# Local similarities in a pipelined convolution stage: the next image's input, its norms and the next round's first rows are loaded elsewhere and at other times

## The chip, the cores and the metric

The kernel runs on one core of one Trainium2 chip. The metric is the device time of one execution in microseconds (us). A core has TensorE (PE), VectorE (DVE), ScalarE (ACT), GpSimd (POOL) and SyncE (SP), each with an instruction queue of its own, and 16 DMA engines. SP issues DMAs in the kernel before.

## The reference, cut to what matters

The network has four parts on `x` of shape (32, 32, 56, 56). The change touches the second, which compares each pixel with its 5 x 5 neighbourhood:

```python
patches = _extract_patches(x)                    # 25 shifted copies, zero padded
dot = jnp.einsum('bchw,bckhw->bkhw', x, patches)
norm_x = jnp.sqrt(jnp.sum(x * x, axis=1))
norm_p = jnp.sqrt(jnp.sum(patches * patches, axis=1))
sim = dot / jnp.maximum(norm_x[:, None] * norm_p, EPS)
likelihood = (sim + 1.0) * 0.5
weight = likelihood * spatial_weight[None, :, None, None]
out = jnp.einsum('bckhw,bkhw->bchw', patches, weight)
```

Each part is applied as `x + part(groupnorm(x))`, with every channel of every image normalised by itself; the first part (a DCT) and the third (a gate per channel) frame this one. The fourth part, with sorting networks and attention, takes the later stages and is not touched.

## The kernel before, in words

The stage of the local similarities handles eight tiles of 128 partitions (4 images x 32 channels, 3136 pixels each) in ten rounds. A round has up to three parts, for three different tiles. *Start* (`a_start_vector`, `a_start_scalar`) loads tile `start` into `xt[1 - k]`, adds the DCT rows `yt`, normalises it, computes norms of all pixels and the similarities for 12 taps (the other 12 are the same values shifted, the centre is the thirteenth) and writes them to `simd` in DRAM. *Taps* (`a_vector`) runs over 26 steps: 2 halves of the image x 13 taps (`NS`); in each step DVE multiplies the normalised image with the broadcast similarity rows (two instructions, lines 681 and 685), and PE adds the result into PSUM with a diagonal matrix per tap (lines 736 and 740). *End* (`a_end_vector`) computes the gate of the tile before, stores the image (`x3d`) and a padded normalised image (`xpad`). Rounds 2 to 7 have all three parts, round 0 only start, round 1 start and taps, round 8 taps and end, round 9 only end. Each engine does its share of the other parts between the steps: `beside(n)` on DVE, the `if n == ...` branches on PE and SP.

The similarity rows come through three buffers `sbuf`, one per step in turn. SP loads step n with four broadcast DMAs (`s_load`, line 507) once step n - 3 is done (`a_g`). `g1` and `g2` are double buffered: step n waits for PE's accumulation n - 2 (`a_acc`). `read_half` (line 695) adds a finished half from PSUM to the image, at step 13 and after step 25.

The norms: ScalarE squares the normalised image into `rnc`, 56 small matmuls (line 765) sum over channels, DVE computes reciprocal roots, two transposes (line 776) turn them. `rn_sync` on SP writes them to DRAM (`rnd`) and reads them back in 24 copies of four rows each into `rnc` and `sim` (lines 519, 520), so that line 666 can multiply the norms of a pixel with those of its neighbour. `similarity(h)` (line 639) multiplies this with the dots of half h, which PE sums in six batches (`dots`, line 749) from DVE's products (`batch`, line 631). `sim_sync` stores the similarities.

At a round's end every engine drains, SP clears the stage's semaphores and lets all go (`close_round`, lines 260 to 267). All of SP's work in a round stands in one order in `a_sync` (line 531): row loads by step, `end_out` at n = 8, `x_in` at n = 9, which waits for the store of the previous image in the same buffer and for `a_xp`, `xp_out` at n = 11, `rn_sync` at n = 19, and after the loop the similarities.

Of the kernel before, what the change touches and what calls it, by code (L numbers as in the profile page):

```python
# [16 lines left out]
N = H * W  # L17
P = 128
TB = P // C
# [174 lines left out]
def program(nc, x, wdct_t, keep, ident_in, same_batch, same_head, shifts, sw, gate_w, temp,  # L194
# [4 lines left out]
    with ctx:  # L199
# [213 lines left out]
        def setup_tensor(pe):  # L413
# [18 lines left out]
            for g in range(NG):  # L432
# [8 lines left out]
                for n, (a, b) in enumerate(mm):  # L441
# [17 lines left out]
                  a_rnl, a_sst, a_pr, a_dot, a_sh, a_g, a_acc, a_half, *a_ld, a_yv, a_yc, a_e, a_x3, a_xp]  # L459
        a_init_done, a_tail = sem("a_init", early), sem("a_tail", early)  # L460
# [40 lines left out]
        def s_load(sp, par, n):  # L501

            h, m, _ = step(n)
            skip = 0 if h else R1 * W
            src = simd[par, m, :, HN * h - R1 * W + skip:HN * h + HN]
            for b in range(TB):
                sp.dma_start(sbuf[n % 3][C * b:C * b + C, skip:],
                             src[b].unsqueeze(0).to_broadcast([C, HN + R1 * W - skip])).then_inc(a_ld[n % 3], 16)

        def rn_sync(sp, par):  # L510

            sp.wait_ge(a_rt, 2)
            sp.dma_start(rnd[0:TB * N].rearrange("(r n) -> r n", n=TC), nrt).then_inc(a_rnw, 16)
            sp.dma_start(simd[1 - par, NH].rearrange("b (k n) -> (b k) n", n=TC), ntt).then_inc(a_rnw, 16)
            sp.wait_ge(a_rnw, 32)
            images = rnd[0:TB * N].rearrange("(b n) -> b n", n=N)
            for m, (dh, dw) in enumerate(HALF_TAPS):
                at = C * (m // NT3) + TB * (m % NT3)
                sp.dma_start(rnc[at:at + TB, :], images).then_inc(a_rnl, 16)
                sp.dma_start(sim[at:at + TB, :],  # L520
                             rnd[W * dh + dw:W * dh + dw + TB * N].rearrange("(b n) -> b n", n=N)).then_inc(a_rnl, 16)

        def sim_sync(sp, par):

            for h in range(2):
                sp.wait_ge(a_sh, h + 1)
                for j in range(NJ):
                    sp.dma_start(simd[1 - par, NT3 * j:NT3 * j + NT3, :, HN * h:HN * h + HN].rearrange("t b n -> (t b) n"),
                                 sim[C * j:C * j + ROWS_J, HN * h:HN * h + HN]).then_inc(a_sst, 16)
# [91 lines left out]
        def a_start_vector(chain, o, n):  # L621

            dve, link, x = chain.dve, chain.link, xt[o]
# [19 lines left out]
            if n == 10:  # L643
                dve.wait_ge(a_x, 16)
                dve.wait_ge(a_y, 16 * TB)
                link(nc.vector.tensor_tensor(x, x, yt, ALU.add))
            if n == 11:
                chain.moments(x)
            if n == 12:
                chain.normalise(xi[o], x).then_inc(a_norm, 1)  # L650
                dve.wait_ge(a_norm, 1)
            if n in (13, 14):
                batch(n - 13)
            if n == 15:
                dve.wait_ge(a_nrm, 1)
                link(nc.vector.tensor_scalar_max(nr, nr, 1e-18))
                link(nc.vector.reciprocal(nr, nr))
                newton(link, nr, n2, nt)
                link(nc.vector.tensor_tensor(nt, nr, nr, ALU.mult))
                nc.vector.scalar_tensor_tensor(out=nt, in0=nt, scalar=1e8, in1=n2, op0=ALU.min,  # L660
                                               op1=ALU.mult).then_inc(a_nt, 1)
            if n == 16:
                batch(2)
            if n == 20:
                dve.wait_ge(a_rnl, 16 * 2 * NH)
                link(nc.vector.tensor_tensor(sim, rnc, sim, ALU.mult))
                similarity(0)
            if n in (21, 22, 23):
                batch(n - 18)
            if n == 25:  # L670
                similarity(1)

        def a_vector(dve, k, beside):

            def weighted(n):
                h, m, (dh, dw) = step(n)
                r, s, out_ = HH * h + R1, sbuf[n % 3], n % 2
                dve.wait_ge(a_ld[n % 3], 16 * TB * (n // 3 + 1))
# [31 lines left out]
        def a_end_scalar(act):  # L710
            a_root_scalar(act, 1)
            act.wait_ge(a_yc, 1)
            nc.scalar.activation(small[:, 13:14], gatep, ACT.Exp, scale=-1.0).then_inc(a_e, 1)
            a_root_scalar(act, 2)

        def a_start_scalar(act, o, norms):
            a_root_scalar(act, norms + 1)
            act.wait_ge(a_norm, 1)
            nc.scalar.activation(img3(rnc), xi[o], ACT.Square).then_inc(a_sq, 1)
            act.wait_ge(a_n2, 1)  # L720
            nc.scalar.activation(n2, n2p, ACT.Copy).then_inc(a_n2e, 1)
            act.wait_ge(a_n2e, 1)
            nc.scalar.activation(nr, n2, ACT.Sqrt).then_inc(a_nrm, 1)
            act.wait_ge(a_tp, 1)
            for v, p in ((nrt, turnp[0]), (ntt, turnp[1])):
                nc.scalar.activation(v, p, ACT.Copy).then_inc(a_rt, 1)

        def a_tensor(pe, taps, ends, starts):
# [25 lines left out]
            for n in range(2 * NS):  # L754
# [6 lines left out]
                if starts:  # L761
                    if n == 13:
                        pe.wait_ge(a_sq, 1)
                        for i in range(NB):
                            last = nc.tensor.matmul(n2p.rearrange("p (b k) -> p b k", b=TB)[:, :, i],
                                                    rnc[:, TC * i:TC * i + TC], ones4[:, 0::C], start=True, stop=True)
                        last.then_inc(a_n2, 1)
                        pe.wait_ge(a_n2e, 1)
                        dots(0)
                    if n == 14:  # L770
                        dots(1)
                    if n == 16:
# [6 lines left out]
                    if n in (21, 22, 23):  # L779
                        if n == 21:  # L780
                            pe.wait_ge(a_sh, 1)
                        dots(n - 18)
# [17 lines left out]
        def a_round_scalar(act, k, ends, starts):  # L800
            if ends:
                a_end_scalar(act)
            if starts:
                a_start_scalar(act, 1 - k, 2 if ends else 0)
            end_round(act, "act")

        def a_round_vector(dve, k, ends, starts, taps=True):
            steps = Chain(dve)

            def beside(n):  # L810
                if ends and n > 1:
# [4 lines left out]
            if ends:  # L816
                for n in range(2):
                    a_end_vector(steps, 1 - k, n)
# [988 lines left out]
        def _(sp):  # L1807
# [5 lines left out]
            close_round(sp, a_sems)  # L1813
            a_sync(sp, None, 1, 0)
            close_round(sp, a_sems)
            with sp.Fori(0, (T - 2) // 2) as i:
                for k in (1, 0):
                    a_sync(sp, i * 2 + 1 - k, i * 2 + 3 - k, k)
                    close_round(sp, a_sems)
            a_sync(sp, T - 2, None, (T - 1) % 2)  # L1820
            close_round(sp, a_sems)
            a_sync(sp, T - 1, None, T % 2, taps=False)
# [191 lines left out]
```

## Time and profile before

| what | value |
|---|---|
| median of 3 runs | 15142.0 us (15140.57 to 15142.44) |
| profiled execution: time, span | 15131.19 us, 15129.3 us |
| busy over the span: DVE, ACT, PE, POOL | 91%, 47%, 45%, 40% |
| stage of the local similarities | about 211 to 2160 us |
| mean granted TensorE clock over the span | 0.712 |

The granted clock is given as a share of 2.4 GHz: 1.00 is that level and 0.50 is 1.2 GHz. The time of the profiled execution is 1.9 us more than its span and 10.8 us less than the median of the runs. Busy shares over the whole span say little of this stage, since the sorting stages behind it are the longer part.

### The profile page before, as it was taken

Reading aid. Unit: us, or ns where it says so; the run is one execution under the profiler, and the core shown is the slowest. Engines: PE = TensorE matmul, PEld = TensorE weight load, DVE = VectorE, ACT = ScalarE, POOL = GpSimd, SP = SyncE. Lnnn points to the kernel's source line nnn. Section 1 sums busy time; section 2 is a strip of 40 time slices with the busy share of each in tenths; the row PEclk is TensorE's granted clock in tenths of the full one; section 3 lists DMA queues with packets and bytes.
Section 4 is the critical chain, followed back from the end, with each engine's and each line's share of the span. In section 5 each row is a group of like instructions: output and inputs, shape, how many; then the busy total and the mean of one; then the engine's idle time right before and its main releaser. Section 6 shows DMA issues by size and latency. Waiting matters only on the chain. (4 is left out here: it accounts for less than half of the span.)

```text
span 15129.3 us, 121619 instructions
## 1 busy us (share of the span) xinstructions
PE 6739.8 (45%) x42188; PEld 2753.7 (18%) x42188; DVE 13763.9 (91%) x8241; ACT 7104.4 (47%) x6587; POOL 6003.8 (40%) x4372
## 2 busy tenths in 40 slices
PE   4777744481025625714814723833732015433310
PEld 2443421120012211211201211211211002111100
DVE  4777778899999999999999999999999999989978
ACT  0000003355575565565565566566566555444443
POOL 0000000066666666666666666666666640000000
PEclk8888877795557857856956966966866557666655
DMA  1554553110001000100100100100100001221232
GB/s 33 123 134 109 131 118 76 55 43 13 12 12 35 27 12 30 32 12 30 31 12 26 36 12 23 38 12 12 45 17 12 33 29 53 84 66 54 77 76 66
DMA packets 343162, 699.24 MB, mean 46 GB/s; under 512 B 71581, under 2 KB 275582, under 8 KB 331702
## 3 DMA queue, kind: packets, MB, share of 16 engines
q1 hardware_dynamic: 342518, 691.17, 17.1%
q8 instruction: 342, 5.60, 0.2%
q14 instruction: 302, 2.47, 0.1%
HBM read 480.98 MB, written 209.95 MB: 46 GB/s over the span
## 5 line engine op out<-in xcount | busy, mean ns | idle before, releaser
L1183 DVE COPY_PREDICATED arena<-psum,arena 128x4096 f32<-128x4096 uint32 (+26 forms) x1456 | 4009.6, 2771 | 46.4 <-ACT psum L1143 45.8
L1190 DVE COPY_PREDICATED arena<-psum,arena 128x4096 f32<-128x4096 uint32 (+26 forms) x1456 | 3969.2, 2742 | 42.0
L1009 PE MATMUL psum<-arena,wt 128*32 128x448 f32 x31360 | 3224.9, 573 | 1239.5 <-DMA arena<-xpad 698.8
L1108 POOL TENSOR_TENSOR arena<-arena 128x1024 int32<-128x1024 int32 (+26 forms) x1456 | 2077.7, 1433 | 3061.6 <-DVE arena L1175 3058.2
L1094 POOL TENSOR_TENSOR arena<-arena 128x1024 bf16<-128x1024 f32 (+26 forms) x1456 | 1975.6, 1363 | 3284.0 <-SPq L267 3081.3
L1131 ACT ACTIVATE arena<-arena 128x4096 f32<-128x4096 f32 (+26 forms) x1456 | 3071.7, 2126 | 71.1 <-DVE arena L1190 38.0
L1151 ACT ACTIVATE masks<-psum 128x512 fp8e4<-128x512 f32 (+27 forms) x1256 | 923.6, 736 | 3563.6 <-DVE arena L1190 3562.5
L1100 POOL TENSOR_TENSOR arena<-arena 128x1024 int32<-128x1024 int32 (+26 forms) x1456 | 2006.1, 1384 | 0.0
L1009 PEld LDWEIGHTS psum<-arena,wt 128*32 128x32 f32 x31360 | 1039.5, 115 | 3427.5 <-issue 2326.4
L1399 PE MATMUL psum<-ident,arena 128*112 128x128 f32 x896 | 197.1, 386 | 2443.1 <-ACT arena L1318 1879.8
L1175 DVE TENSOR_TENSOR arena<-arena 128x1024 f32<-128x1024 f32 (+26 forms) x1456 | 1163.4, 812 | 100.4 <-POOL arena L1100 100.4
L1633 ACT ACTIVATE arena<-arena 128x2048 f32<-128x2048 f32 (+28 forms) x364 | 766.9, 2124 | 871.5 <-DVE arena L1666 869.7
L1668 DVE COPY_PREDICATED arena<-arena 128x2048 f32<-128x2048 uint8 (+28 forms) x364 | 974.2, 2693 | 75.4 <-ACT arena L1633 75.4
L1666 DVE COPY_PREDICATED arena<-arena 128x2048 f32<-128x2048 uint8 (+28 forms) x364 | 970.1, 2681 | 10.0
L1143 ACT ACTIVATE psum<-arena 128x512 f32<-128x512 bf16 (+10 forms) x1248 | 912.8, 731 | 0.0
L736 PE MATMUL psum<-arena 128*128 128x392 f32 x1664 | 657.3, 542 | 388.0 <-DVE arena L685 342.1
L1710 PE MATMUL psum<-masks,arena 128*128 128x512 fp8e4 (+3 forms) x992 | 325.9, 505 | 1103.6 <-DMA masks<-row_masks 633.2
L1443 PE MATMUL psum<-ident,arena 128*128 128x128 f32 x256 | 70.9, 432 | 1589.8 <-DVE arena L1377 1589.8
L681 DVE SCALAR_TENSOR_TENSOR arena<-arena 128x1568 f32<-128x1568 f32 x208 | 372.3, 1790 | 344.2 <-DMA arena<-simd 222.7
L1455 PE MATMUL psum<-arena 128*128 128x392 f32 x1024 | 573.5, 729 | 210.4 <-ACT arena L1310 78.8
L1399 PEld LDWEIGHTS psum<-ident,arena 128*112 128x112 f32 x896 | 155.3, 199 | 2499.6 <-ACT arena L1318 1890.5
L708 ACT ACTIVATE small<-small 128x1 f32<-128x1 f32 x24 | 4.9, 203 | 1287.8 <-DVE small L588 1287.8
(131 smaller groups left out, 7837.8 us busy)
## 6 DMA issues: line engine op xcount, KB each, us to landing
arena<-xpad SPq DMA_DIRECT2D x896, 108.5 KB, 2.3
arena<-simd SPq DMA_DIRECT2D x416, 210.0 KB, 4.3
arena<-simd SPq DMA_DIRECT2D x416, 196.0 KB, 4.4
xpad<-arena SPq DMA_DIRECT2D x8, 1924.0 KB, 14.6
arena<-in_x SPq DMA_DIRECT2D x8, 1568.0 KB, 7.3
x3d<-arena SPq DMA_DIRECT2D x8, 1568.0 KB, 5.3
prodd<-arena SPq DMA_DIRECT2D x8, 1568.0 KB, 5.1
arena<-prodd SPq DMA_DIRECT2D x8, 1568.0 KB, 14.0
```

The costliest lines, as they stand in the source:

```text
L1009: last = nc.tensor.matmul(psum[C * b:C * b + C, n % C_BANKS, 0:CROWS * W], wt[:, g, C * w:C * w + C], cx[i % 2][b][:, y0:y0 + CROWS, x0:x0 ...
L1094: last = nc.gpsimd.tensor_tensor(packed_view(dbuf, here, piece, 1), lo, hi, ALU.subtract)
L1100: last = nc.gpsimd.tensor_tensor(packed_view(stmp, here, piece, 1), lo, hi, ALU.add)
L1108: last = nc.gpsimd.tensor_tensor(hi, packed_view(stmp, here, piece, 1), lo, ALU.subtract)
L1131: last = nc.scalar.activation(packed_view(ptmp, here, piece, NP), pair_views(pay[b], piece, NP)[0], ACT.Copy)
L1143: nc.scalar.activation(pmask[:, at:at + n], dbuf[:, here:here + n], ACT.Relu).then_inc(d_mw[k], 1)
L1151: last = nc.scalar.activation(masks[:, q % 4, lo:hi].bitcast(mybir.dt.float8e4), pmask[:, at:at + hi - lo], ACT.Sign, saturate=False)
L1175: last = nc.vector.tensor_tensor(lo, lo, hi, ALU.min)
L1183: last = nc.vector.copy_predicated(lo, wide_mask(q, k, piece, here), hi)
L1190: last = nc.vector.copy_predicated(hi, wide_mask(q, k, piece, here), packed_view(ptmp, here, piece, NP))
L1666: last = nc.vector.copy_predicated(hi, mask, packed_view(utmp, here, piece, NP))
L1668: last = nc.vector.copy_predicated(lo, mask, hi)
```

## The change

The input of the next tile is loaded into `rnc` (free at that time) at the round's very start, normalised there between steps 3 and 5, and copied into `xt[1 - k]` by ScalarE later, when the stores of the previous tile allow it. The square goes into `sim`. All steps of the start part stand earlier (first batch of products at step 8 instead of 13, product of the norms at 16 instead of 20, last similarity at 22 instead of 25). The norms and the similarities are written and read by DMAs that ScalarE issues. The row loads of steps 0 to 2 of the next round are issued by SP before the round's close, on six semaphores of their own (`a_pre`), and so that the first three buffers come free in time, steps 24 and 25 use buffers 1 and 2 (`PLACE`). The end part's first two pieces move behind steps 0 and 1.

```diff
+        PLACE = [n % 3 for n in range(2 * NS - 2)] + [1, 2]
+        BEFORE = [max((m for m in range(n) if PLACE[m] == PLACE[n]), default=None) for n in range(2 * NS)]
+        TURN = [max(m for m in range(2 * NS) if PLACE[m] == i) for i in range(3)]
+        def load_of(k, n):
+            if n < 3:
+                return a_pre[k][n], 1
+            return a_ld[PLACE[n]], sum(PLACE[m] == PLACE[n] for m in range(3, n + 1))
...
-        def a_sync(sp, end, start, k, taps=True):
+        def a_sync(sp, end, start, k, taps=True, more=True):
...
-            def x_in():
-                if end is not None:
-                    sp.wait_ge(a_st3, 16)
-                    sp.wait_ge(a_xp, 1)
-                sp.dma_start(xt[1 - k], x_t[start]).then_inc(a_x, 16)
+            if start is not None:
+                sp.dma_start(rnc, x_t[start]).then_inc(a_x, 16)
                 for b in range(TB):
                     sp.dma_start(yt[C * b:C * b + 2, :], ydct_t[start, b]).then_inc(a_y, 16)
-
             for n in range(2 * NS):
-                if taps:
-                    if n >= 3:
-                        sp.wait_ge(a_g, n - 2)
+                if taps and n >= 3:
+                    sp.wait_ge(a_g, BEFORE[n] + 1)
                     s_load(sp, k, n)
                 if end is not None and n == 8:
                     end_out()
-                if start is not None and n == 9:
-                    x_in()
-                if end is not None and n == 11:
+                if end is not None and n == 10:
                     xp_out()
-                if start is not None and n == 19:
-                    rn_sync(sp, k)
+            if more:
+                if start is not None:
+                    sp.wait_ge(a_sst, 16 * 2 * NJ)
+                for n in range(3):
+                    if taps:
+                        sp.wait_ge(a_g, TURN[n] + 1)
+                    s_load(sp, 1 - k, n)
             if start is not None:
-                sim_sync(sp, k)
-                sp.wait_ge(a_sst, 16 * 2 * NJ)
                 sp.wait_ge(a_x, 16)
                 sp.wait_ge(a_y, 16 * TB)
...
-            if n == 10:
+            if n == 3:
                 dve.wait_ge(a_x, 16)
                 dve.wait_ge(a_y, 16 * TB)
-                link(nc.vector.tensor_tensor(x, x, yt, ALU.add))
-            if n == 11:
-                chain.moments(x)
-            if n == 12:
-                chain.normalise(xi[o], x).then_inc(a_norm, 1)
+                link(nc.vector.tensor_tensor(rnc, rnc, yt, ALU.add))
+            if n == 4:
+                chain.moments(rnc)
+            if n == 5:
+                chain.normalise(xi[o], rnc).then_inc(a_norm, 1)
                 dve.wait_ge(a_norm, 1)
-            if n in (13, 14):
-                batch(n - 13)
-            if n == 15:
+            if n in (8, 9):
+                batch(n - 8)
+            if n == 10:
                 dve.wait_ge(a_nrm, 1)
...
+            if n == 12:
+                batch(2)
             if n == 16:
-                batch(2)
-            if n == 20:
                 dve.wait_ge(a_rnl, 16 * 2 * NH)
                 link(nc.vector.tensor_tensor(sim, rnc, sim, ALU.mult))
                 similarity(0)
-            if n in (21, 22, 23):
-                batch(n - 18)
-            if n == 25:
+            if n in (17, 18):
+                batch(n - 14)
+            if n == 20:
+                batch(5)
+            if n == 22:
                 similarity(1)
...
+        def a_round_scalar(act, k, ends, starts):
+            if ends:
+                a_root_scalar(act, 1)
+                act.wait_ge(a_yc, 1)
+                nc.scalar.activation(small[:, 13:14], gatep, ACT.Exp, scale=-1.0).then_inc(a_e, 1)
+            if starts:
+                a_root_scalar(act, 2 if ends else 1)
+                act.wait_ge(a_norm, 1)
+                nc.scalar.activation(img3(sim), xi[1 - k], ACT.Square).then_inc(a_sq, 1)
+            if ends:
+                a_root_scalar(act, 3 if starts else 2)
+            if starts:
+                if ends:
+                    act.wait_ge(a_st3, 16)
+                    act.wait_ge(a_xp, 1)
+                nc.scalar.activation(xt[1 - k], rnc, ACT.Copy).then_inc(a_xc, 1)
...
+                rn_scalar(act, k)
+                sim_scalar(act, k)
+            end_round(act, "act")
```

`rn_scalar` and `sim_scalar` issue the same DMAs as `rn_sync` and `sim_sync` did, from ScalarE; `rn_scalar` also waits for `a_xc` ahead of the 24 copies. In `a_tensor` the 56 small matmuls move from n = 13 to 7, the dots from 13, 14, 16, 21, 22, 23 to 8, 9, 12, 17, 18, 20, and the transposes from 16 to 12. In `a_round_vector` the end part's pieces 0 and 1, which ran ahead of step 0, are called with the others. The closes also clear `a_xc` and the round's three `a_pre`.

## Rows read from the trace of the kernel before

**Rows 1.** Windows by round: first, one in the middle, full rounds' ends, round 8

```profile
core 0: us, PE busy (x) PEld busy (x) DVE busy (x) ACT busy (x) POOL busy (x), PEclk, DMA share, GB/s
354.08:576.86 222.78, 169.40 (x650) 91.88 (x650) 150.84 (x113) 4.05 (x6) 0.00 (x0) 0.88 0.50 114
576.86:807.74 230.88, 172.32 (x652) 92.80 (x652) 171.19 (x148) 7.20 (x11) 0.00 (x0) 0.87 0.51 125
807.74:1042.02 234.28, 171.30 (x652) 92.52 (x652) 171.20 (x148) 7.19 (x11) 0.00 (x0) 0.88 0.51 124
...
1738.11:1968.45 230.34, 175.03 (x652) 94.30 (x652) 171.27 (x147) 7.20 (x11) 0.00 (x0) 0.86 0.52 126
1968.45:2127.70 159.25, 137.92 (x402) 77.47 (x402) 111.58 (x93) 3.14 (x5) 0.00 (x0) 0.94 0.65 159
```

**Rows 2.** DVE in order of time, one full round: instructions after idle time

```profile
start us, us, engine line op out<-in xcount [idle before <-releaser]
807.74 3.78 DVE L585 BATCH_NORM_STATS2 stats<-arena 128x6 f32<-128x448 f32 x7 [2.27 <-SPq L267]
...
826.54 1.79 DVE L681 SCALAR_TENSOR_TENSOR arena<-arena 128x1568 f32<-128x1568 f32 x1 [4.55 <-PE psum L740]
...
877.54 1.79 DVE L681 SCALAR_TENSOR_TENSOR arena<-arena 128x1568 f32<-128x1568 f32 x1 [6.74 <-DMA arena<-simd]
...
922.46 6.90 DVE L631 TENSOR_TENSOR arena<-arena 128x1568 f32<-128x1568 f32 x4 [10.34 <-PE psum L749]
...
983.61 1.79 DVE L681 SCALAR_TENSOR_TENSOR arena<-arena 128x1568 f32<-128x1568 f32 x1 [25.16 <-DMA arena<-simd]
...
1042.02 1.15 DVE L585 BATCH_NORM_STATS2 stats<-arena 128x6 f32<-128x448 f32 x2 [5.28 <-issue]
```

**Rows 3.** DVE in the same round: steps, batch and a full pass

```profile
815.09 1.79 DVE L681 SCALAR_TENSOR_TENSOR arena<-arena 128x1568 f32<-128x1568 f32 x1
...
818.50 1.78 DVE L681 SCALAR_TENSOR_TENSOR arena<-arena 128x1568 f32<-128x1568 f32 x1
...
901.82 6.89 DVE L631 TENSOR_TENSOR arena<-arena 128x1568 f32<-128x1568 f32 x4
...
987.02 3.42 DVE L666 TENSOR_TENSOR arena<-arena 128x3136 f32<-128x3136 f32 x1
```

**Rows 4.** PE in order of time: small matmuls, dots, accumulations, cold and at full clock

```profile
908.90 7.76 PE L765 MATMUL psum<-arena 128*112 128x4 f32 x56
...
917.02 5.36 PE L749 MATMUL psum<-arena 128*32 128x392 f32 x32 [0.35 <-ACT arena L721]
...
929.41 2.84 PE L749 MATMUL psum<-arena 128*32 128x392 f32 x32 [1.57 <-DVE arena L631]
...
987.16 4.50 PE L736 MATMUL psum<-arena 128*128 128x392 f32 x8 [21.75 <-DVE arena L685]
991.50 2.80 PE L740 MATMUL psum<-arena 128*128 128x392 f32 x8
...
1054.63 4.89 PE L736 MATMUL psum<-arena 128*128 128x392 f32 x8 [19.91 <-DVE arena L685]
```

**Rows 5.** The norms' way: SP in a full round; round 0; its DMA share

```profile
949.25 0.30 SPq L513 DMA_DIRECT2D rnd<-arena  x1
...
277.80 0.32 SPq L513 DMA_DIRECT2D rnd<-arena  x1
...
304.40 3.43 DVE L666 TENSOR_TENSOR arena<-arena 128x3136 f32<-128x3136 f32 x1 [33.00 <-DMA arena<-rnd]
...
285.00:290.00 5.00, 0.00 (x0) 0.00 (x0) 0.00 (x0) 0.00 (x0) 0.00 (x0) 0.50 0.23 38
```

**Rows 6.** DMA issues by kind: KB, median us to landing; issue time of row loads

```profile
arena<-simd SPq DMA_DIRECT2D x416, 210.0 KB, 4.3
...
xpad<-arena SPq DMA_DIRECT2D x8, 1924.0 KB, 14.6
arena<-in_x SPq DMA_DIRECT2D x8, 1568.0 KB, 7.3
...
L507 SPq DMA_DIRECT2D arena<-simd x832: 302/421/1740, 354.1 to 2104.5; - x167
```

More of the change, by code:

```diff
@@ L459, in program @@
                   a_rnl, a_sst, a_pr, a_dot, a_sh, a_g, a_acc, a_half, *a_ld, a_yv, a_yc, a_e, a_x3, a_xp]
+        a_xc = sem("a_xc", early)
+        a_pre = [[sem(f"a_pre{k}{i}", early) for i in range(3)] for k in range(2)]
+        a_sems.append(a_xc)
         a_init_done, a_tail = sem("a_init", early), sem("a_tail", early)
@@ L503, in s_load @@
+        def s_load(sp, k, n):
             h, m, _ = step(n)
             skip = 0 if h else R1 * W
-            src = simd[par, m, :, HN * h - R1 * W + skip:HN * h + HN]
+            src = simd[k, m, :, HN * h - R1 * W + skip:HN * h + HN]
             for b in range(TB):
[L507 to L529, printed above, removed]
-        def a_sync(sp, end, start, k, taps=True):
+                sp.dma_start(sbuf[PLACE[n]][C * b:C * b + C, skip:],
+                             src[b].unsqueeze(0).to_broadcast([C, HN + R1 * W - skip])).then_inc(load_of(k, n)[0], 16)
@@ L621, in a_start_vector @@
         def a_start_vector(chain, o, n):
-            dve, link, x = chain.dve, chain.link, xt[o]
+            dve, link = chain.dve, chain.link
             def batch(q):
@@ L676, in weighted @@
                 h, m, (dh, dw) = step(n)
-                r, s, out_ = HH * h + R1, sbuf[n % 3], n % 2
-                dve.wait_ge(a_ld[n % 3], 16 * TB * (n // 3 + 1))
+                r, s, out_ = HH * h + R1, sbuf[PLACE[n]], n % 2
+                loaded, count = load_of(k, n)
+                dve.wait_ge(loaded, 16 * TB * count)
                 if n >= 2:
@@ L708, in a_root_scalar, with rn_scalar @@
             nc.scalar.activation(small[:, 3:4], small[:, 2:3], ACT.Sqrt).then_inc(a_sqo, 1)
[L710 to L726, printed above, removed]
+        def rn_scalar(act, k):
+            act.wait_ge(a_rt, 2)
+            act.dma_start(rnd[0:TB * N].rearrange("(r n) -> r n", n=TC), nrt).then_inc(a_rnw, 16)
+            act.dma_start(simd[1 - k, NH].rearrange("b (k n) -> (b k) n", n=TC), ntt).then_inc(a_rnw, 16)
+            act.wait_ge(a_rnw, 32)
+            act.wait_ge(a_xc, 1)
+            images = rnd[0:TB * N].rearrange("(b n) -> b n", n=N)
+            for m, (dh, dw) in enumerate(HALF_TAPS):
+                at = C * (m // NT3) + TB * (m % NT3)
+                act.dma_start(rnc[at:at + TB, :], images).then_inc(a_rnl, 16)
+                act.dma_start(sim[at:at + TB, :],
+                              rnd[W * dh + dw:W * dh + dw + TB * N].rearrange("(b n) -> b n", n=N)).then_inc(a_rnl, 16)
@@ new lines, in sim_scalar @@
+        def sim_scalar(act, k):
+            for h in range(2):
+                act.wait_ge(a_sh, h + 1)
+                for j in range(NJ):
+                    act.dma_start(simd[1 - k, NT3 * j:NT3 * j + NT3, :, HN * h:HN * h + HN].rearrange("t b n -> (t b) n"),
+                                  sim[C * j:C * j + ROWS_J, HN * h:HN * h + HN]).then_inc(a_sst, 16)
+            act.wait_ge(a_sst, 16 * 2 * NJ)
+        def a_round_scalar(act, k, ends, starts):
[14 more added lines that the diff above has]
+                nc.scalar.activation(xt[1 - k], rnc, ACT.Copy).then_inc(a_xc, 1)
+                act.wait_ge(a_n2, 1)
+                nc.scalar.activation(n2, n2p, ACT.Copy).then_inc(a_n2e, 1)
+                act.wait_ge(a_n2e, 1)
+                nc.scalar.activation(nr, n2, ACT.Sqrt).then_inc(a_nrm, 1)
+                act.wait_ge(a_tp, 1)
+                for v, p in ((nrt, turnp[0]), (ntt, turnp[1])):
+                    nc.scalar.activation(v, p, ACT.Copy).then_inc(a_rt, 1)
+                rn_scalar(act, k)
+                sim_scalar(act, k)
+            end_round(act, "act")
@@ L761, in a_tensor @@
                 if starts:
-                    if n == 13:
+                    if n == 7:
                         pe.wait_ge(a_sq, 1)
@@ L765, in a_tensor @@
                             last = nc.tensor.matmul(n2p.rearrange("p (b k) -> p b k", b=TB)[:, :, i],
-                                                    rnc[:, TC * i:TC * i + TC], ones4[:, 0::C], start=True, stop=True)
+                                                    sim[:, TC * i:TC * i + TC], ones4[:, 0::C], start=True, stop=True)
                         last.then_inc(a_n2, 1)
                         pe.wait_ge(a_n2e, 1)
[L769 to L772, printed above, removed]
+                    if n in (8, 9):
+                        dots(n - 8)
+                    if n == 12:
                         dots(2)
@@ L778, in a_tensor @@
                         pe.wait_ge(a_rt, 2)
[L779 to L782, printed above, removed]
+                    if n == 17:
+                        pe.wait_ge(a_sh, 1)
+                    if n in (17, 18):
+                        dots(n - 14)
+                    if n == 20:
+                        dots(5)
         def a_init(dve):
@@ L798, in a_init_sync @@
             sp.wait_ge(a_tail, 16)
[L800 to L805, printed above, removed]
         def a_round_vector(dve, k, ends, starts, taps=True):
@@ L810, in beside @@
             def beside(n):
-                if ends and n > 1:
+                if ends:
                     a_end_vector(steps, 1 - k, n)
@@ L814, in beside @@
                     a_start_vector(steps, 1 - k, n)
-            if ends:
-                for n in range(2):
-                    a_end_vector(steps, 1 - k, n)
             if taps:
@@ L1812, in _ @@
             a_sync(sp, None, 0, 1, taps=False)
-            close_round(sp, a_sems)
+            close_round(sp, a_sems + a_pre[1])
             a_sync(sp, None, 1, 0)
-            close_round(sp, a_sems)
+            close_round(sp, a_sems + a_pre[0])
             with sp.Fori(0, (T - 2) // 2) as i:
@@ L1818, in _ @@
                     a_sync(sp, i * 2 + 1 - k, i * 2 + 3 - k, k)
[L1819 to L1822, printed above, removed]
+                    close_round(sp, a_sems + a_pre[k])
+            a_sync(sp, T - 2, None, (T - 1) % 2, more=False)
+            close_round(sp, a_sems + a_pre[(T - 1) % 2])
+            a_sync(sp, T - 1, None, T % 2, taps=False, more=False)
             close_round(sp, a_sems)
```

1 line of the change is left out of this document (removed).

## Prediction

> **What bounds the kernel now.** I read the page first, for the slices: VectorE (DVE) is the busiest engine all through, but in the stage with the local similarities (from about 200 to 2160 us) it is busy only seven to eight tenths, and TensorE (PE) hardly less. The windows by round come next: six full rounds follow each other, 231.9 us each in the mean (six, from 576.86 to 1968.45), and in the one shown DVE is busy 171.2 of 234.3 us and PE 171.3 us [rows 1]. So neither engine is saturated; each waits for the other or for data, 63 us of a round. The list of DVE's instructions in order of time then says where DVE stood still [rows 2]: 4.55 us at step 2 for PE, 6.74 us at step 10 for a row load, 10.34 us before the second batch of products for the dots, 25.16 us at step 20 for a row load, and 2.3 or 6.9 us (5.28 us, then more at the first instructions) at a round's close; the rest are waits for PE below 5 us. The reader is to see that the two waits for loads come where the SP queue did something else first: the input behind two waits (line 541), and the norms (line 510).
>
> **What the 25 us are.** SP wrote the norms at 949.25 [rows 5]. 24 copies of four rows each follow in the same queue, and the loads of steps 20 and 21 stand behind them. In round 0, where no row loads run, the norms leave at 277.80 and the product of line 666 starts at 304.40: 26.6 us, and over 285 to 290 only 0.23 of the 16 DMA engines are busy [rows 5]. Four engines carry all 24 copies, about 1.02 us each, one 12.5 KB row per engine and copy. A row load, spread over all sixteen, must get through these four as well, and in one queue it comes last. A row load alone (four copies of 210 KB) lands 4.3 us after its issue [rows 6].
>
> **Pieces I count with.** DVE: a step is 3.4 us (two instructions, 815.09 to 818.50), steps 12 and 25 half of it; a batch of four products 6.9; a pass over 3136 columns 3.4; the moments and the normalising together 7.35 (807.74 to 815.09) [rows 2, 3]. In all, 172 us per round, and the change leaves them as they are. PE: an accumulation is two halves of 2.80 us (lines 736 and 740), which overlap at their ends, 5.3 us from start to start at full clock where the two follow without a gap (987.16 to 991.50 is the cold one); after the idle time at a round's close the first half took 4.89 us, after the 21.75 us stall 4.50 us, so that a cold start costs some 2 us once; six dots of 2.84 us, the first 5.36 us at the lower clock; the 56 small matmuls of the norms 7.76 us [rows 4].
>
> **The change, part by part, on a full round.** Time 0 is the moment the round is let go.
>
> *The head.* Before, moments and normalising (7.35 us) ran ahead of step 0, and PE was idle. Now step 0 is first, its load having been issued in the round before; PE starts at 3.4 instead of 10.8 us. The two parts lie behind steps 0 and 1, and cover the cold accumulation: the 4.55 us at step 2 go. The input load is issued at 0 and lands in about 7 us [rows 6]; DVE wants it after step 3, at 24.6 us: hidden. Adding DVE's pieces, step 5 with gate and second normalising ends at 45.7, step 7 at 56.8, the padded image at 59.5.
>
> *Copy of the input on ScalarE, and its waits.* ScalarE now waits for the store of the previous image (issued about 43, landed about 49) and for the padded image (59.5), then copies 3136 columns (about 2.9 us, as its square of the same size) to 62.4. Behind it stands the copy of the norms, and for that one PE waits. PE does accumulation 7 from 56.8 to 62.1 and the 56 small matmuls until 69.9. So the copy is covered by 7.5 us; without that cover it would cost up to 2.9 us. The big store (xpad, 14.6 us) is issued at 59.8 and row load 11 at 62.9 behind it, landing about 79; step 11 starts at 91. So the 6.74 us at step 10 go, and nothing takes their place.
>
> *Dots.* PE: accumulation 8 to 75.5, first dots to 78.3 at full clock and 80.8 at the lower one. DVE comes to its second batch at 73.1: it waits 5 to 8 us instead of 10.34. From there DVE: batch to 87, step 10, norm arithmetic (2.6), steps 11 and 12, third batch, ending at B = 105 (103 if the clock is full). Dots, two transposes, two copies: the norms can leave at B + 3.8.
>
> *The norms on ScalarE's queue.* Alone, line 666 could start 26.6 us later, at B + 30.4. DVE meanwhile does steps 13 to 16 and the half's read, with PE's pace as its limit (step 15 waits for accumulation 13, step 16 for 14) and arrives at B + 19.3. So a wait stays, in a new place: 11 us at least, at step 16 instead of before step 20. On top comes what the loads of steps 17, 18 and 19, issued at B + 8.7, + 14 and + 19.3 (and half of 16), take from the four engines. Bounds for this delay, which I call c: 0, if the two queues fill each other's gaps; 3.5 x 4.3 = 15 us, if the work simply adds. No row shows two queues at once. A gap is there to be filled: a 12.5 KB row costs 1.02 us here, while the input load moves eight such rows per engine in 7.3 us, latency included [rows 6]; but the four engines are busy throughout. I take 10, nearer to the sum. The Trainium skill ("DMA: Bandwidth & Descriptors", section "Queues, rings and completion order") says that an engine serves its queues in turn, packet by packet; by it the work adds, c would be near 15, and the round 5 us longer than in my sum; no row of before shows two such queues at once. ScalarE's issue of 24 copies is bounded by SP's, about 0.3 us each [rows 5], and from above by the 1.02 us at which the engines take them: no cost either way; nothing else waits for ScalarE until the close.
>
> *The tail, from the product of line 666 (R).* Product and similarity to R + 5.4; steps 17 to 25 with three batches. Up to step 20 DVE leads, then PE: its accumulations 20 to 25 run end to end, the last ends at R + 66.6, the half is read at R + 68.6. Before, only steps 21 to 25 lay behind this point. Loads 24 and 25 have one step less of lead: 24 is issued when step 22 ends (R + 46) and is wanted at R + 53.4, 25 at R + 51.5, wanted at R + 58.7: both over 7 us against 1.7 for issue and 4.3, hidden; if not, some 1 us a round.
>
> *The close.* The similarities now leave after step 22 (R + 48) and have landed at about R + 53; the three loads of the next round are issued by R + 62. So the close hangs on the half's read as before, plus four more semaphores to clear (2.3 us clear 31 now: 0.3 us). Mean of both kinds of close with that: 4.6 us.
>
> **Sum.** 105 + 30.4 + 10 + 68.9 (0.3 for the cold start) + 4.6 = 218.9 us against 231.9: 13 us a round, 78 us over six. Bounds: c = 0 and a full clock give 206.5 (152 us over six), c = 15 gives 223.9 (48 us), and PE 1 us slower per round takes another 6.
>
> Round 1 (222.8 us [rows 1]) has no end part; PE bounds its first steps already. By the same pieces B is 93.7 and its length 206: 17 us less. But 12 loads at 0.42 us [rows 6] are now issued before round 0 closes, 5 us, and the input and load 3 queue behind them, 3 us: 9 us are left (bounds 2 to 21). Round 8 (159.3 us) has neither norms nor input: PE starts 7.4 us earlier and the rest is its own pace, 150.7 by the pieces: 8.5 us. Round 9 and the later stages: nothing.
>
> Altogether 78 + 9 + 8.5 = 95 us. Against the profiled execution (15131.2, span 15129.3) that is 15036; the median of the runs is 10.8 us above the profiled one, so I predict 15047.
>
> **Rivals.**
> *The queues don't disturb each other* (c below 5). For it: the gaps above. Against it: the step-20 load issued at 959 landed after 24 us, and the DMA engines are busy half the time, mostly with row loads [rows 1]. Gain 125 to 180, some 14990.
> *The work on the four engines adds in full*, with c from 15 to 20. A row load would count up to 5.6 us, its 1.3 us of issue included. The Trainium skill (the same page, section "Issuing engines are not separate DMA queues") speaks for this one: issuing from another engine saves only issue time; no row here shows it. What it would do here: line 666 starts at B + 45 to 50, the wait at step 16 is 26 to 31 us, as large as the 25.16 us that it replaces. 95 less 7 x 5 to 7 x 10 us leaves 60 to 25: 15082 to 15117.
> *Slower: the norms land so late that the wait at step 16 outgrows all that is saved.* In before they had until step 20, with 18 us of steps, batch and stalls between; now only steps 13 to 16. Each microsecond costs seven (rounds 1 to 7). All is eaten when they land 13.6 us later than I say, at B + 54; slower by 30 us from B + 58 on, when the copies take 2.1 times the 24.5 us they take alone. With 2.5 times, at B + 67: 15142 + 90 = 15230. Against it: this needs more than the added work of all loads issued in the time.
> *The change doesn't do what it says*: the early loads land no earlier than they are wanted, since they wait for steps 24 and 25 of the same buffers, or PE, cold after the stall at step 16, stays slow through a tail that it now bounds. A doubled first half after a 21.75 us stall, back at 2.80 right after [rows 4], speaks against the second. Some 15130.
>
> **How the numbers follow.** Forecast (c 5 to 15, 60 to 125 us gained): 0.54. Undisturbed: 0.15. Added in full: 0.17, of which 0.09 ends within 0.2%. Slower: 0.08. No effect: 0.06. A measurement here tells 0.2%, 30 us, from no change. So faster 0.54 + 0.15 + 0.08 = 0.77, within 0.09 + 0.05 = 0.14, slower 0.09. The range runs from 14965 (undisturbed, nearly to its bound) to 15125, short of the last two rivals, and leaves out some 2 in 10.
>
> **What would show it.** In a full round of the changed kernel: no DVE wait at step 2 and none for a row load at step 10 or 20; 5 to 8 us before the second batch; one wait of 15 to 27 us ahead of line 666's product, for arena<-rnd, in every round from 1 to 7 (11 would mean undisturbed, over 35 the slower rival); PE waits of 2 to 5 us at steps 21 to 25; a period near 219 us; round 8 near 151. The prediction is wrong if row loads 17 to 20 land late beside the norms, if PE waits for the norms' copy behind ScalarE's input copy, or if the closes grow.

## The result, and the profile after

The changed kernel takes 15077.05 us (median of 5 runs, 15071.54 to 15082.82), the kernel before 15142.0 (5 runs): ratio 0.9957, 95% interval 0.9943 to 0.9972, some 65 us less where 95 were forecast. The profiled execution has a span of 15070.0 us, 59.3 less than before.

The windows by round answer to [rows 1]: six full rounds from 571.85 to 1914.44, 223.8 us each against 231.9, and round 8.

```profile
core 0: us, PE busy (x) PEld busy (x) DVE busy (x) ACT busy (x) POOL busy (x), PEclk, DMA share, GB/s
571.85:797.35 225.50, 172.67 (x652) 94.34 (x652) 171.25 (x148) 10.02 (x12) 0.00 (x0) 0.88 0.53 128
797.35:1023.42 226.07, 171.03 (x652) 93.66 (x652) 171.16 (x148) 10.02 (x12) 0.00 (x0) 0.88 0.52 128
...
1693.19:1914.44 221.25, 171.44 (x652) 92.82 (x652) 171.25 (x147) 10.02 (x12) 0.00 (x0) 0.89 0.53 131
1914.44:2067.94 153.50, 138.28 (x402) 77.63 (x402) 111.47 (x93) 3.14 (x5) 0.00 (x0) 0.96 0.59 149
```

DVE's work is the same; only its idle time moved. In order of time, one full round, DVE's instructions after idle time (to hold against [rows 2]):

```profile
start us, us, engine line op out<-in xcount [idle before <-releaser]
797.35 1.79 DVE L672 SCALAR_TENSOR_TENSOR arena<-arena 128x1568 f32<-128x1568 f32 x1 [2.92 <-SPq L267]
...
878.69 6.90 DVE L619 TENSOR_TENSOR arena<-arena 128x1568 f32<-128x1568 f32 x4 [8.45 <-PE psum L772]
...
916.21 1.79 DVE L672 SCALAR_TENSOR_TENSOR arena<-arena 128x1568 f32<-128x1568 f32 x1 [4.04 <-PE psum L763]
921.47 1.79 DVE L672 SCALAR_TENSOR_TENSOR arena<-arena 128x1568 f32<-128x1568 f32 x1 [1.77 <-PE psum L763]
948.91 3.42 DVE L654 TENSOR_TENSOR arena<-arena 128x3136 f32<-128x3136 f32 x1 [23.95 <-DMA arena<-rnd]
...
1015.96 1.98 DVE L686 TENSOR_TENSOR arena<-arena,psum 128x392 f32<-128x392 f32 x4 [6.04 <-PE psum L759]
```

The waits at steps 2, 10 and 20 are gone. In their place stands one of 23.95 us before the product of the norms (line 654 now), nearly as long as the 25.16 us before. Over the whole stage, DVE's waits in sum (us, times, longest), after:

```profile
DVE arena L654 <- DMA arena<-rnd: 204.9, 8, 28.4
DVE arena L672 <- PE psum L763: 106.3, 56, 4.7
DVE arena L619 <- PE psum L772: 81.3, 13, 11.6
```

and before:

```profile
DVE arena L681 <- DMA arena<-simd: 222.7, 14, 26.7
DVE arena L681 <- PE psum L740: 120.5, 47, 5.3
DVE arena L631 <- PE psum L749: 94.6, 11, 12.5
...
DVE arena L666 <- DMA arena<-rnd: 33.0, 1, 33.0
```

So 255.7 us of waiting for DMAs became 204.9, and some 28 us of waits for PE went from steps and batches (the half's read, line 695 before, waits 48.3 us for PE instead of 38.7). Of the 51 us that the DMA waits lost, 12 only changed their name. In round 1 the first step stood 12.38 us before the change, charged to its row load, and 12.39 us after it, charged to the round's close:

```profile
359.94 1.79 DVE L681 SCALAR_TENSOR_TENSOR arena<-arena 128x1568 f32<-128x1568 f32 x1 [12.38 <-DMA arena<-simd]
```

```profile
355.31 1.79 DVE L672 SCALAR_TENSOR_TENSOR arena<-arena 128x1568 f32<-128x1568 f32 x1 [12.39 <-SPq L267]
```

The first line is from the kernel before, the second from the changed one.

The norms' way in the full round shown above (797.35 to 1023.42), ScalarE's queue and then, after a stall, PE (to hold against [rows 4, 5]; PE's first two lines are the 56 small matmuls and the first half of the accumulation behind them):

```profile
859.66 8.40 PE L788 MATMUL psum<-arena 128*112 128x4 f32 x56
868.42 4.76 PE L759 MATMUL psum<-arena 128*128 128x392 f32 x8 [0.35 <-ACT arena L741]
...
907.18 0.38 ACTq L704 DMA_DIRECT2D rnd<-arena  x1
907.60 0.45 ACTq L705 DMA_DIRECT2D simd<-arena  x1
...
912.58 0.26 ACTq L711 DMA_DIRECT2D arena<-rnd  x1
...
957.81 4.44 PE L759 MATMUL psum<-arena 128*128 128x392 f32 x8 [25.88 <-DVE arena L676]
962.09 2.83 PE L763 MATMUL psum<-arena 128*128 128x392 f32 x8
```

The first copy in round 0 of the kernel before, where no row loads run:

```profile
279.85 0.25 SPq L519 DMA_DIRECT2D arena<-rnd  x1
```

From the first of the two writes to the first copy 5.4 us pass, in that round 0 some 2 us (277.80 to 279.85); from the first copy to the product 36.3 us, in round 0 about 24.5. Together 41.7 against 26.6 us: c is 15.1 us in this round, and 14.7 to 16.9 in rounds 1 to 7 (41.3 to 43.5 us from write to product). The base itself moves: round 0 of the changed kernel needs 23.1 us (276.86 to 299.99), and against that c would be 3.5 us larger.

### The profile page after: what moved, and what is told of

Its sections match the earlier page's. It is cut to its first block and busy times, and to the rows that moved or that the text cites. A ratio compares the mean times of both kernels' runs of the same rounds, so it can differ in the third digit from the quotient of the medians.

```text
span 15070.0 us, 121660 instructions
## 1 busy us (share of the span) xinstructions
PE 6719.5 (45%) x42188; PEld 2750.0 (18%) x42188; DVE 13765.0 (91%) x8241; ACT 7124.7 (47%) x6595; POOL 6003.7 (40%) x4372
## 5 line engine op out<-in xcount | busy, mean ns | idle before, releaser
L759 PE MATMUL psum<-arena 128*128 128x392 f32 x1664 | 669.7, 551 | 366.2 <-DVE arena L676 345.0
L1469 PE MATMUL psum<-arena 128*128 128x392 f32 x1024 | 572.2, 727 | 210.1 <-ACT arena L1324 78.8
L763 PE MATMUL psum<-arena 128*128 128x392 f32 x1536 | 543.3, 495 | 0.0
```

## The experiments

Each is timed beside the kernel before on the same chip (its medians there: 15140.08 us for experiments 1 to 4, 15138.18 for 5 to 8, 15142.57 for 9 and 10, 15140.99 for 11). Ratios are to it. Differences to the changed kernel's 15077.05 us compare runs on different chips; the kernel before lies within 4 us of its 15142.0 on all of them.

**1. Norms issued by SP again, behind row load 16.**

```diff
                     s_load(sp, k, n)
...
+                if start is not None and n == 16:
+                    rn_sync(sp, k)
...
-                rn_scalar(act, k)
```

> The changed kernel, but the norms' two writes and 24 copies are issued by SP again, right behind row load 16, as early as their data allows. Theory A (work on the four engines adds; whoever stands first is served first): in one queue the copies go ahead of loads 17 to 19, so the wait before the product of the norms falls from 24 us to 10 to 14 us, loads 17 to 19 land just in time, and a full round is 8 to 12 us shorter than in the changed kernel: some 15010 to 15030 us. Theory B (the queue of its own is what pays, as the change has it): loads 17 and 18 are late by 10 us or more behind the copies and the time is that of the changed kernel or above, 15077 to 15140 us.

15026.95 us, 0.9924 (0.9911 to 0.9938): 50 us less than the changed kernel. The change with the norms left to SP is worth 113 us; ScalarE's queue takes some 50 of them back. The time is theory A's, but the wait is 16 to 20 us in rounds 1 to 7, more than it said:

```profile
891.61 0.25 SPq L533 DMA_DIRECT2D arena<-rnd  x1
...
899.67 5.41 SPq L520 DMA_DIRECT2D arena<-simd  x12
...
921.63 3.43 DVE L670 TENSOR_TENSOR arena<-arena 128x3136 f32<-128x3136 f32 x1 [19.70 <-DMA arena<-rnd]
```

From the first copy to the product 30 us pass, not 24.5, although the row loads stand behind the copies in one queue. Standing first protects only in part. The loads do not overtake the copies on the four engines. The trace has 64 landings for row load 17, sixteen for each of its four DMAs: 48 of them lie between 903.0 and 906.9, the other 16, four engines' worth, only between 919.1 and 924.6, as the copies come to their end (their last landing is at 921.6). Rounds 1 to 7 all show this order. What changes is the speed of the copies' own packets, one row of 12.5 KB each. By the trace's packet times they take 1.12 us in the mean in this round, 1.00 to 1.17 in rounds 1 to 7, against 0.82 and 0.86 in round 0 of this run and of the kernel before. Meanwhile the DMA share goes from a quarter, the copies' four engines, to nearly 1, the loads on the other twelve beside them, and back:

```profile
895.00:900.00 5.00, 5.00 (x17) 2.91 (x16) 3.23 (x2) 0.00 (x0) 0.00 (x0) 1.00 0.25 45
900.00:905.00 5.00, 5.00 (x16) 2.85 (x16) 1.93 (x2) 0.00 (x0) 0.00 (x0) 1.00 0.95 169
905.00:910.00 5.00, 3.90 (x12) 1.89 (x10) 0.00 (x0) 0.00 (x0) 0.00 (x0) 1.00 1.03 156
910.00:915.00 5.00, 0.00 (x0) 0.00 (x0) 0.00 (x0) 0.00 (x0) 0.00 (x0) 0.81 1.01 191
915.00:920.00 5.00, 0.00 (x0) 0.00 (x0) 0.00 (x0) 0.00 (x0) 0.00 (x0) 0.50 0.25 58
```

(The last two columns are the DMA share and GB/s.) In the changed kernel, with two queues, it is otherwise: in the round shown, 8 landings of row load 17 lie between 927.3 and 932.7, 16 of load 18 between 932.1 and 941.4 and 16 of load 19 between 937.8 and 947.5, all in among those of the copies, the last of which is at 948.9. There the four engines serve both by turns.

**2. The product of the norms behind step 19 instead of 16.**

```diff
-            if n == 16:
+            if n == 19:
                 dve.wait_ge(a_rnl, 16 * 2 * NH)
...
-            if n in (17, 18):
-                batch(n - 14)
-            if n == 20:
+            if n in (20, 21):
+                batch(n - 17)
+            if n == 22:
                 batch(5)
-            if n == 22:
+            if n == 24:
                 similarity(1)
```

> The changed kernel with the product of the norms behind step 19 instead of 16, the last three batches behind steps 20, 21, 22 and the last similarity behind 24. Theory A (the 24 us wait is bare time, in which three steps at PE's pace of 5.3 us fit): the wait falls to 8 to 14 us, since loads 20 and 21 now add their work too, and a round is 7 to 15 us shorter: 14985 to 15030 us. Theory B (what is hidden there is given back in the tail and at the close, where the similarities now leave later): within 20 us of the changed kernel.

15017.73 us, 0.9919 (0.9905 to 0.9933): theory A in time, with a different inside. In one full round, DVE:

```profile
695.08 1.79 DVE L672 SCALAR_TENSOR_TENSOR arena<-arena 128x1568 f32<-128x1568 f32 x1 [3.04 <-DMA arena<-simd]
...
708.77 1.79 DVE L672 SCALAR_TENSOR_TENSOR arena<-arena 128x1568 f32<-128x1568 f32 x1 [10.19 <-DMA arena<-simd]
...
717.44 1.79 DVE L672 SCALAR_TENSOR_TENSOR arena<-arena 128x1568 f32<-128x1568 f32 x1 [5.18 <-DMA arena<-simd]
...
723.55 3.43 DVE L654 TENSOR_TENSOR arena<-arena 128x3136 f32<-128x3136 f32 x1 [2.62 <-DMA arena<-rnd]
```

The row loads of steps 17, 18 and 19 are late too, 18 us in sum: they and the copies slow each other. The product's own wait had hidden that.

**3. Twelve copies less.** The kernel leaves out the copies of the norms into `rnc`; the product then takes what lies there, so that the similarities are not those of the reference.

```diff
-                act.dma_start(rnc[at:at + TB, :], images).then_inc(a_rnl, 16)
...
-                dve.wait_ge(a_rnl, 16 * 2 * NH)
+                dve.wait_ge(a_rnl, 16 * NH)
```

> The changed kernel without the 12 copies of the norms into rnc (the product then takes the input rows that lie there, so this part of the computation is changed). Theory A (the four engines' time per copy sets the wait): 12 copies less take 12 us alone and 15 to 18 us beside row loads off it, the wait is 6 to 10 us, a round 14 to 18 us shorter, 14950 to 14980 us. Theory B (latency of writing and reading through DRAM, or the row loads, set it): the wait keeps more than 18 us, over 15040 us.

14960.93 us, 0.9878 (0.9863 to 0.9893); theory A. The wait before the product is 7.2 and 8.0 us in two full rounds. Over rounds 1 to 7 it is 7.7 us in the mean against 25.2 in the changed kernel, 17.5 us less for 12 copies: 1.4 to 1.5 us each beside the row loads.

**4. The head as before** (loads 0 to 2 issued in the round itself, the end part's pieces 0 and 1 ahead of step 0).

```diff
+            if taps:
+                for n in range(3):
+                    s_load(sp, k, n)
             if start is not None:
                 sp.dma_start(rnc, x_t[start]).then_inc(a_x, 16)
...
-            if more:
-                if start is not None:
-                    sp.wait_ge(a_sst, 16 * 2 * NJ)
-                for n in range(3):
...
             if start is not None:
+                sp.wait_ge(a_sst, 16 * 2 * NJ)
...
+            if ends:
+                for n in range(2):
+                    a_end_vector(steps, 1 - k, n)
```

> The changed kernel with only the head as before: row loads 0 to 2 are issued at the round's start and the end part's moments and normalising run ahead of step 0. Theory A (the head is worth what DVE waited for PE at steps 2 and 5 before): a round 5 to 7 us longer, 15110 to 15130 us. Theory B (the early head is eaten by the wait for the norms or for the dots later): 15070 to 15090 us.

15125.6 us, 0.9988 (0.9979 to 0.9997): theory A. The head is worth some 49 us. The moments run ahead of step 0 again (574.67), and the wait for PE at step 2 is back (593.67):

```profile
574.67 3.79 DVE L570 BATCH_NORM_STATS2 stats<-arena 128x6 f32<-128x448 f32 x7 [2.58 <-SPq L267]
...
593.67 1.79 DVE L669 SCALAR_TENSOR_TENSOR arena<-arena 128x1568 f32<-128x1568 f32 x1 [4.74 <-PE psum L760]
```

**5. Experiments 1 and 2 together** (the two diffs above).

> Norms issued by SP behind row load 16 (as in the first experiment) and their product behind step 19 (as in the second). Theory A (first come, first served in one queue; loads 17 to 19 stand behind the copies): step 17 now waits for its load, 14 to 18 us, where the product waited before, and the product waits no more; the tail is shorter by the steps that lie ahead of it, but they start late. Against the first experiment (15027 us) 0 to 10 us less a round is the most: 14965 to 15030 us. Theory B (both gains add): 15077 less 50 and 60, about 14967 us or below.

15055.1 us, 0.9946 (0.9932 to 0.9959): worse than either, and a miss for both theories. A full round has a wait of 22.47 us for row load 17, which stands behind all copies in the one queue, as load 20 did in the kernel before; the product no longer covers it:

```profile
936.57 1.79 DVE L688 SCALAR_TENSOR_TENSOR arena<-arena 128x1568 f32<-128x1568 f32 x1 [22.47 <-DMA arena<-simd]
```

**6. Wide copies.** Three more writes of the norms; `rnc` is read in 4 copies of 12 rows.

```diff
+            for t in range(NT3):
+                act.dma_start(rn3[TB * N * t:TB * N * t + TB * N].rearrange("(r n) -> r n", n=TC), nrt).then_inc(a_rnw, 16)
...
+            for j in range(NJ):
+                act.dma_start(rnc[C * j:C * j + ROWS_J, :], rn3.rearrange("(r n) -> r n", n=N)).then_inc(a_rnl, 16)
...
-                act.dma_start(rnc[at:at + TB, :], images).then_inc(a_rnl, 16)
```

> The changed kernel, with the norms written three times more to DRAM, so that rnc is read in 4 copies of 12 rows (over twelve engines, if the number of engines follows the number of rows) instead of 12 copies of 4. Theory A (the wait is the time of the four busiest engines): 16 copies instead of 24 there, 8 to 12 us less, three more writes add about 1 us: the wait falls to 13 to 17 us, a round is 6 to 11 us shorter, 15005 to 15035 us. Theory B (bytes or the row loads set it, the bytes being the same): within 15 us of 15077.

15017.96 us, 0.9922 (0.9909 to 0.9936), wait 15.79 us in a full round: theory A. The bytes read are the same, only their share on the busiest engines is smaller (the engine shares are given with experiment 11, where nothing runs beside the copies).

**7. The kernel before, with only the norms' DMAs moved to ScalarE.**

```diff
-                if start is not None and n == 19:
-                    rn_sync(sp, k)
...
                 a_start_scalar(act, 1 - k, 2 if ends else 0)
+                rn_scalar(act, k)
```

> The kernel before, with only the norms' DMAs moved from SP to ScalarE; every step stays at its place. Theory A (one engine serves its queues in turn and the work adds): loads 20 and 21 share with the copies instead of standing behind them; step 20 starts 8 to 15 us earlier, but the product behind it then waits for the copies about as long as was won: a round 0 to 4 us shorter, 15115 to 15145 us. Theory B (the queue of its own removes the 25 us wait): 20 us less a round, 15000 us or below.

15169.81 us, 1.002 (1.0011 to 1.0029): alone, this part of the change costs 32 us. Both theories missed it: A's range ended at 15145, B's at 15000. The wait at step 20's load is gone, but the product behind it waits longer than the load did:

```profile
1005.70 3.42 DVE L651 TENSOR_TENSOR arena<-arena 128x3136 f32<-128x3136 f32 x1 [30.95 <-DMA arena<-rnd]
```

It starts 39.5 us after the first copy (966.21). The copies themselves take longer: from the start of the first 12.5 KB packet to the end of the last, 32.7 to 36.3 us in rounds 1 to 7, against 26.2 to 29.9 in the kernel before, where the row loads stand behind them in one queue.

**8. Experiments 1 and 6 together.**

> First experiment (norms on SP behind load 16) together with the wide copies of rnc. Theory A: from the first experiment's wait of 16 to 20 us another 8 us go, a round is 6 to 9 us shorter than there: 14970 to 14990 us, which would beat both kernels. Theory B: as the first experiment, 15020 us or above.

14994.19 us, 0.9907 (0.9892 to 0.9923), wait 12.46 us in a full round: nearest to theory A, some 4 us above its range.

**9. Experiment 6, with the product behind step 18.** Batches behind 19, 20, 21, last similarity behind 23.

```diff
-            if n == 16:
+            if n == 18:
-                dve.wait_ge(a_rnl, 16 * 2 * NH)
+                dve.wait_ge(a_rnl, 16 * (NH + NJ))
```

> The wide copies of rnc on ScalarE's queue (sixth experiment, 15018 us) with the product behind step 18 instead of 16, the batches behind 19, 20, 21, the last similarity behind 23. Theory A (two steps at PE's pace fill part of the 16 us wait, as three did in the second experiment; loads 18 and 19 are slowed by the copies meanwhile): 4 to 7 us less a round, 14970 to 14995 us. Theory B (the row loads' delay beside the copies takes it all, as in the fifth): 15010 us or above.

14977.87 us, 0.9895 (0.9878 to 0.9911): theory A. In a full round the product no longer waits; step 18 does, 10.93 us, for its row load.

**10. Row load 17 is held back until the norms have landed.**

```diff
                     sp.wait_ge(a_g, BEFORE[n] + 1)
+                    if start is not None and n == 17:
+                        sp.wait_ge(a_rnl, 16 * 2 * NH)
                     s_load(sp, k, n)
```

> The changed kernel, norms on ScalarE's queue as there, but SP issues row load 17 only when all 24 copies have landed. Theory A (what costs is that loads 17 to 19 take their turns on the four engines between the copies, whichever queue issues them): the wait before the product falls to 12 to 17 us, load 17 lands about when it is wanted, and the time is that of the first experiment, within 15 us of 15027. Theory B (ScalarE's queue is slower by itself): the wait stays above 20 us and the time at 15070 or above, since the loads come late on top.

14981.39 us, 0.9896 (0.9879 to 0.9912): 96 us less than the changed kernel for one added wait. The wait of 13.03 us is theory A's; the time is not, it lies 31 us below the range around 15027 (15012 to 15042). ScalarE's queue isn't slow, so theory B falls. A took the first experiment for the undisturbed case, which it was not; here the copies run undisturbed:

```profile
881.85 0.25 ACTq L713 DMA_DIRECT2D arena<-rnd  x1
...
905.43 3.43 DVE L656 TENSOR_TENSOR arena<-arena 128x3136 f32<-128x3136 f32 x1 [13.03 <-DMA arena<-rnd]
...
911.59 1.79 DVE L674 SCALAR_TENSOR_TENSOR arena<-arena 128x1568 f32<-128x1568 f32 x1 [0.73 <-DMA arena<-simd]
```

23.6 us pass from the first copy to the product, as in round 0, and load 17 is 0.73 us late. Against the 36.3 us of the changed kernel that is 12.7 us less, close to three row loads of 4.3 us.

**11. Experiments 10 and 6 together, the best version.**

> Row load 17 held back until the norms have landed (tenth experiment, 14981 us) together with the wide copies of rnc. Theory A (undisturbed, the 24 copies take 1.02 us each on four engines, 16 take 8 us less): the wait before the product falls from 13 us to 5 to 7 us, a round 5 to 8 us shorter: 14925 to 14950 us, the best version. Theory B (undisturbed, the bytes or the extra writes set it): 14970 us or above.

14944.5 us, 0.9868 (0.9851 to 0.9884): theory A; 196 us less than the kernel before, 133 less than the changed one; the wait is 6.77 us in a full round. Here the reshaping can be seen: while the wide copies run (870 to 876) the DMA share is 0.59 to 0.78, about twelve engines of sixteen where it is highest, and then, with the narrow copies alone (876 to 884), 0.21 to 0.25.

## Why the prediction was right, and where it was off

*The head*: right. Step 2 and step 10 wait for nothing; experiment 4 prices the head at some 49 us.

*ScalarE's copy of the input*: no wait for it shows. *Dots*: the second batch waits 8.45 us where 5 to 8 were said; the first dots took 2.84 us, as at full clock, but the small matmuls 8.40 us instead of 7.76 and the accumulation behind them 7.4 (868.42 to 875.85) instead of 5.3. B, the end of the third batch, is 106.1 us instead of 105.

*The norms on ScalarE's queue*: the place and kind of the new wait were right, the size was not. The mis-sized term is c: 10 us taken, 15.1 measured, the upper bound. A round at c = 15 was worked out as 223.9 us; it measured 223.8, which is in part luck, since B came 1 us later and the closes were 0.8 us shorter. These 5 us a round are some 29 of the 36 us by which the profiled execution (15071.54 us) lies above its forecast of 15036; rounds 1 and 8 are the other 7. The median lies 5.5 us above the profiled execution now, not 10.8, and so only 30 us above 15047. The range held because it had c's upper bound inside. The reason given for the lower value, gaps that the other queue could fill, isn't borne out: experiment 3 has a copy at 1.4 us beside the row loads against 1.02 alone. Part of c, 3.4 us, is the writes, which I had not charged by themselves. Holding the loads back from step 17 on (experiment 10) leaves that part, 5.6 us from write to first copy, and takes off 12.7 us behind it. So the mechanism of the rival "added in full" was the one that came; I had given it 0.17. The time lies at the edge between the two, 65 us gained, still inside the forecast's own 60 to 125, and 5 us below the rival's 15082. Its rule in the Trainium skill ("DMA: Bandwidth & Descriptors", section "Issuing engines are not separate DMA queues") agrees with experiment 7 in that the other queue by itself saved nothing; that it cost 32 us is what the run shows.

*The tail*: 68.9 us from the product to the end of the half's read, 69.0 measured (948.91 to 1017.94); the waits for PE at steps 23 to 25 are only 0.4 to 1.8 us, where 2 to 5 were named as a sign. *The close*: 3.8 us in the mean of six, 4.6 said. *Rounds 0 and 1*: round 1 is let go 1.2 us later than before, not 5, but takes 216.5 us (355.31 to 571.85) where 206 were worked out, with a wait of 27.45 us ahead of the product; it ends 5 us earlier than before instead of 9. *Round 8*: 153.5 us, not 150.7. The pieces give 49 + 5 + 6 = 60 us, which is the difference of the spans.

What the prediction lacked is the worth of the parts by themselves: it priced a delay of the copies by the loads, but not what the same move costs against leaving them with SP, and experiments 1 and 7 show that as a loss of 50 and 32 us inside a change that gains by its other parts. What stays open is why copies ahead in one queue were still slowed (experiment 1). It is not that the loads got in between on the four engines, since their parts there landed only as the copies ended; the copies' packets took 1.12 us instead of some 0.85 while the other twelve engines were busy, and what it is that all sixteen share was not tested.

## What to carry to other kernels

A small transfer on few engines is slow for its bytes, and other traffic makes it slower: most from another queue, and still somewhat when that traffic stands behind it in the same queue. If something waits for it, keep other loads back until it has landed, as long as they have the slack, and shape it to use more engines; moving it to another queue moved the wait here and made it longer. Price each part of a compound change by itself.

## What the runs showed of the hardware

24 copies of four 12.5 KB rows (1.2 MB) keep a quarter of the sixteen engines busy (share 0.23 to 0.25). From the start of their first packet to the end of the last they took 19 to 23 us with nothing beside them (round 0 of the kernels before and after, rounds 1 to 7 of experiment 10), 26 to 30 us with row loads behind them in the same queue (kernel before, experiment 1) and 33 to 37 us with row loads in another queue (changed kernel, experiment 7). In one queue the loads' parts on the four engines landed as the copies ended (experiment 1, 919.1 to 924.6); in two queues they landed in among them (changed kernel, 927.3 to 947.5). The same bytes for `rnc` in 4 copies of 12 rows instead of 12 of 4 took 59 us off the changed kernel, and the 16 copies then took 15 us with nothing beside them (experiment 11).
